# First stage of a fused transformer kernel: a new order of every engine's turn

**Profiler page.** One profiled execution on the slowest core, in us unless ns is written; L12 is line 12 of the kernel. 1 busy time (PEld: TensorE's weight loads), 2 busy tenths in 40 slices (PEclk: granted clock), 3 DMA queues, 4 the chain that ended last, 5 costly groups with the idle time before them and its releaser, 6 DMA issues. The chain is left out here.

```text
span 949.9 us, 24421 instructions
## 1 busy us (share of the span) xinstructions
PE 798.1 (84%) x7661; PEld 543.9 (57%) x7662; DVE 672.5 (71%) x2208; ACT 410.5 (43%) x1072; POOL 363.3 (38%) x388
## 2 busy tenths in 40 slices
PE   6788898889888988886449999488999999999985
PEld 5555566556555655564326666355666666666663
DVE  1767777677777767766643333448999999999984
ACT  3344444443444344433213233146565656566651
POOL 1134342443344433434200000146756566666630
PEclk9899999999999999998769999779999999999975
DMA  5252111011101110100021111100111111111100
GB/s 185 100 203 83 28 32 36 21 33 33 33 19 30 33 33 19 30 22 12 20 64 52 46 48 44 40 22 25 29 44 30 40 30 39 30 39 33 29 19 20
DMA packets 53946, 41.09 MB, mean 43 GB/s; under 512 B 6784, under 2 KB 51840, under 8 KB 53120
## 3 DMA queue, kind: packets, MB, share of 16 engines
q1 hardware_dynamic: 50544, 28.24, 10.2%
q10 hardware_dynamic: 1296, 7.91, 2.4%
q0 software_dynamic: 2048, 4.20, 1.4%
HBM read 28.26 MB, written 12.06 MB: 42 GB/s over the span
## 5 line engine op out<-in xcount | busy, mean ns | idle before, releaser
L174 ACT ACTIVATE n_log<-n_var 128x2 f32<-128x2 f32 (+2 forms) x74 | 15.1, 204 | 239.4 <-DVE n_var L197 239.4
L550 POOL TENSOR_TENSOR e<-e,row_max 128x1024 f32<-128x1024 f32 x32 | 60.7, 1897 | 138.8 <-DVE row_max L655 138.8
L1211 POOL TENSOR_TENSOR q_heads<-xq_t,head_scaled 128x512 f32<-128x512 f32 x64 | 66.9, 1066 | 82.8 <-ACT xq_t L1169 82.8
L1018 PEld LDWEIGHTS ps_c<-e_c,v_heads_c 64*64 64x64 f32 x2048 | 69.4, 140 | 29.1 <-issue 22.4
L1018 PE MATMUL ps_c<-e_c,v_heads_c 64*64 64x64 f32 x2048 | 82.4, 229 | 0.9 <-DVE v_heads_c L1264 0.9
L1218 POOL DMA_INDIRECT y_in<-mid_y,idx x32 | 31.3, 979 | 135.1 <-DVE idx L1232 130.2
L1040 PE MATMUL ps_c<-q_heads,xk_t 128*128 128x512 f32 x128 | 74.4, 669 | 2.1 <-POOL q_heads L1211 1.6
L363 PE MATMUL ps<-x_t,wqk 128*128 128x128 f32 x512 | 68.6, 290 | 6.3 <-DVE n_sum L647 5.5
L533 POOL TENSOR_TENSOR k_heads<-k_t,weights 128x1024 f32<-128x1024 f32 x32 | 60.5, 1891 | 17.8 <-ACT k_t L511 17.8
L363 PEld LDWEIGHTS ps<-x_t,wqk 128*128 128x128 f32 x512 | 62.8, 200 | 7.5 <-issue 5.9
L201 DVE SCALAR_TENSOR_TENSOR n_half<-n_guess 128x2 f32<-128x2 f32 (+2 forms) x74 | 51.9, 702 | 21.3 <-ACT n_guess L176 21.3
(11 more groups left out here) (202 smaller groups left out, 2043.4 us busy)
## 6 DMA issues: line engine op xcount, KB each, us to landing
ctx_t<-in_ctx_t SPq DMA_DIRECT2D x32, 128.0 KB, 2.3
w<-in_w ACTq DMA_DIRECT2D x2, 2048.0 KB, 8.1
mid_x<-x SPq DMA_DIRECT2D x64, 64.0 KB, 1.6
xs<-mid_sorted SPq DMA_DIRECT2D x40, 64.0 KB, 1.8
mid_y<-y SPq DMA_DIRECT2D x40, 64.0 KB, 1.6
x_t<-in_x_t SPq DMA_DIRECT2D x32, 64.0 KB, 1.8
x_nat<-in_x SPq DMA_DIRECT2D x32, 64.0 KB, 2.0
b<-in_b ACTq DMA_DIRECT2D x1, 2048.0 KB, 8.3
```

What stands on the lines that cost most here:

```text
L550: pool.tensor_tensor(e[t.m % 2][:, :, :], e[t.m % 2][:, :, :], spread(row_max[t.m % 2][:, :], 2, S), ALU.subtract).then_inc(sub_ready, 1)
L1018: mm = pe.matmul(mix_ps[b][half * S:(half + 1) * S, :], v_heads[rows, half, h * HALF * HD:(h + 1) * HALF * HD], e[t.m][rows, half * HALF + ...
L1211: pool.tensor_tensor(q_heads[:, r, :, :], spread(xq_t[:, r, :], 1, HALF), spread(head_scaled[:, :], 2, S), ALU.mult).then_inc(qexp_ready, 1)
```

**Starting point.**

- time, median of 3 runs: 953.71 us (952.39 to 957.67)
- span of the profiled execution: 949.9 us
- TensorE, VectorE, ScalarE, GpSimd busy over the span: 798.1, 672.5, 410.5, 363.3 us
- granted TensorE clock, first stage, 30-80 / 80-120 / 120-416 us: 0.93 / 0.96 / 0.97 of full speed
- TensorE busy, 30-80 / 80-120 / 120-416 / 416-475 us: 42.04 / 34.81 / 256.57 / 36.42 us
- one turn of TensorE, starts from 261.69 us on: g 261.69, v 263.67, transposes 266.95, st 267.97, q 268.99, v2 269.31, wo 269.76, logits 269.98, k 270.12, cross scores 270.52, transposes of e 271.54, av 272.56, mix 273.49, rank 274.59, next g 274.65
- VectorE, one each: e (read of the scores) 1.28 us, row_max 1.21, sim 0.69, v_heads 0.61 for two, x1 and x2 0.60 for two, 1/den and mixed 0.25 and 0.29, n_half 1.34, n_rstd 0.16
- GpSimd, one each: subtraction on e 1.90 us, k_heads 1.89, scatter 1.02, x1_plus 0.41

**Task.**

```python
x = layernorm(x + L0_attn(x))            # 64 sequences of 64 rows, 128 wide
x = layernorm(x + L0_xattn(ctx_1024, x, mask))
x = layernorm(x + L0_ffn(x))             # 8 experts, top 1
x = layernorm(x + L1_attn(x)); x = layernorm(x + L1_xattn(ctx_1024, x)); x = layernorm(x + L1_ffn(x))

# L0_attn, 8 heads of 128, causal, relu in place of softmax:
Q, K, V = einsum(x, Wq), einsum(x, Wk), einsum(x, Wv)
head_out = einsum('bhnm,bhmv->bnv', where(causal, relu(Q @ K.T), 0) / n, V);  return x + head_out
# L0_xattn, 16 heads of 8:
kv = ctx @ W_kv + b_kv;  q = x @ W_q + b_q
attn = softmax(where(mask == 0, -1e20, q @ k.T / sqrt(8)));  return (attn @ v) @ W_o + b_o
# L0_ffn: logits = x @ w_gate + b_gate; each row goes to the expert of its largest logit
```

**Patch.** In a turn, TensorE does g and v, then k, then st, and only then the three transposes; v2, av, q, wo and the logits follow, then the transposes of e (second half first), the cross scores, the mix and the ranks. The context is loaded once per tile (`ctx_p`, 64 KB) instead of doubled (`ctx_t`, 128 KB); v2 is made with the columns of `x0_wv` sorted by parity of the head, even heads in the first 64 partitions and odd heads in the last 64. k has a place of its own in bank 1, the mix moves from bank 4 to bank 3, and k_heads has two buffers and is expanded one turn earlier. VectorE does both sums and the norm's statistics before the read of the scores, the rest of the norm and the division behind it, row_max after that, and the row numbers in the same turn as the router. The loops run 37 turns instead of 38 (GpSimd keeps 38). In the diff the removed order is left out, as the kernel above shows it.

```diff
+def upto(j, lag):
...
+    n = j.n - lag + 1 if isinstance(j.n, int) else UNROLL * j.q + (j.m - lag + 1)
+    return min(max(n, 0), j.tiles) if isinstance(n, int) else n
...
-        k_heads = new("k_heads", [P, HALF, P])
...
-        v2_ps = ps[:, 1, 0:PER * D]
+        v2_ps, k_ps = ps[:, 1, 0:P], ps[:, 1, 2 * P:3 * P]
-        mix_ps = ps[:, 4, 0:2 * VW].rearrange("p (g n) -> p g n", g=2)
+        mix_ps = ps[:, 3, 0:2 * VW].rearrange("p (g n) -> p g n", g=2)
-        q_ps = k_ps = ps[:, 6, 0:P]
+        q_ps = ps[:, 6, 0:P]
...
+                    sp.dma_start(ctx_t[t.m][:, :], plane(io.ctx_p, t.n)).then_inc(x_loaded[t.m], 16)
...
-                    sp.dma_start(ctx_t[t.m][:, :, :, :].rearrange("p b c n -> p (b c n)"),
-                                 plane(io.ctx_t, t.n)).then_inc(x_loaded[t.m], 16)
...
+            run_turns(sp, step, 5, ahead=4)
...
+            def scores_may_start(j):
+                if t := j.tile(2):
+                    pe.wait_ge(kexp_ready, t.n + 1)
+                    wait(pe, s_read, t.n)
+                    pe.wait_ge(qt_ready, t.n + 1)
             def step(j):
                 if t := j.tile(1):
                     pe.wait_ge(x_loaded[t.m], 48 * (t.q + 1))
                     wait(pe, attn_added, t.n)
...
+                        if h == AH // 2:
+                            wait(pe, vexp_ready, 2 * upto(j, 4))
                         mm = pe.matmul(g_ps[:, h * P:(h + 1) * P], wqk[:, h * D:(h + 1) * D], x_t[t.m][:, :],
...
                             mm.then_inc(g_done, 1)
+                wait(pe, et_ready, 2 * upto(j, 4))
+                if not j.tile(1):
+                    wait(pe, mixed_ready, upto(j, 4))
                 if t := j.tile(1):
...
+                        if b == 1:
+                            wait(pe, mixed_ready, upto(j, 4))
...
                             mm = pe.matmul(v_ps[k * S:(k + 1) * S, b * 512:(b + 1) * 512], x_t[t.m][:, b * S:(b + 1) * S],
...
                         mm.then_inc(v_done, 1)
...
                     pe.wait_ge(g_ready, 2 * t.n + 2)
+                    pe.matmul(k_ps, w("x0_wk"), ctx_t[t.m][:, :], start=True, stop=True).then_inc(k_done, 1)
...
                             mm = pe.matmul(st_ps[k * S:(k + 1) * S, 4 * b:4 * b + 4, :], x_t[t.m][:, b * S:(b + 1) * S],
...
                     mm.then_inc(st_done, 1)
...
+                wait(pe, qt_ready, upto(j, 3))
...
+                    if t := j.tile(lag):
+                        pe.wait_ge(ready, t.n + 1)
+                        mm = pe.transpose(turned_ps[:, k * P:(k + 1) * P], src[t.m % len(src)][:, :], ident)
...
+                    mm.then_inc(turned_done, 1)
                 if t := j.tile(3):
+                    if j.tile(1):
+                        pe.wait_ge(kt_ready, upto(j, 1))
+                    else:
+                        wait(pe, vexp_ready, 2 * t.n)
...
+                            mm = pe.matmul(v2_ps[r * S:(r + 1) * S, b * S:(b + 1) * S], ctx_t[t.m][:, b * S:(b + 1) * S],
...
                 if t := j.tile(1):
                     pe.wait_ge(sim_ready, t.n + 1)
                             mm = pe.matmul(z_ps[b * S:(b + 1) * S, :], sim[:, 4 * b + c, :],
...
                     mm.then_inc(av_done, 1)
+                if j.tile(2) or j.tile(4) or j.tile(5):
+                    pe.wait_ge(turned_ready, j.n - 1)
+                if t := j.tile(2):
+                    pe.matmul(q_ps, w("x0_wq"), turned_t[:, 0:P], start=True, stop=True).then_inc(q_done, 1)
+                if j.tile(4) or j.tile(5):
+                    wait(pe, xattn_added, upto(j, 5))
+                    wait(pe, base_added, upto(j, 6))
+                    if t := j.tile(4):
+                        mm = pe.matmul(wo_ps, turned_t[:, P:2 * P], w("x0_wo"), start=True, stop=True)
+                    if t := j.tile(5):
+                        mm = pe.matmul(lg_ps, turned_t[:, 2 * P:3 * P], w("gate_w"), start=True, stop=True)
+                    mm.then_inc(side_done, 1)
                 if t := j.tile(3):
+                    pe.wait_ge(e_ready, t.n + 1)
...
+                    for half in (1, 0):
+                        if half == 0:
+                            scores_may_start(j)
...
+                            mm = pe.transpose(v_ps[:, c * P:(c + 1) * P], e_flat[:, c * P:(c + 1) * P], ident)
+                        mm.then_inc(et_done, 1)
+                if t := j.tile(2):
+                    if not j.tile(3):
+                        scores_may_start(j)
...
+                            mm = pe.matmul(s_ps[b * S:(b + 1) * S, r, :], q_t[r * S:(r + 1) * S, b * S:(b + 1) * S],
...
+                    mm.then_inc(s_done, 1)
+                if t := j.tile(3):
                     pe.wait_ge(vexp_ready, 2 * t.n + 2)
...
+                    for half in (1, 0):
+                        pe.wait_ge(et_ready, 2 * t.n + 2 - half)
...
+                                mm = pe.matmul(mix_ps[b * S:(b + 1) * S, half, :], e_t[:, c, b * S:(b + 1) * S],
...
                 if t := j.tile(5):
                     pe.wait_ge(chosen_ready, t.n + 1)
...
+                    wait(pe, xattn_added, upto(j, 4))
                     pe.matmul(rank_ps, before_b[:, :], chosen[:, :], start=True, stop=True)
                     pe.matmul(total_ps, ones_b[:, :], chosen[:, :], start=True, stop=True).then_inc(rank_done, 1)
...
+            run_turns(pe, step, 5, ahead=4)
...
                         act.wait_ge(g_done, 2 * t.n + c + 1)
...
+                    keep_v(t, 0)
+                    act.wait_ge(k_done, t.n + 1)
+                    wait(act, kexp_ready, t.n)
+                    act.activation(k_t[:, :], k_ps, ACT.Identity, bias=w("x0_bk")).then_inc(kt_ready, 1)
+                    keep_v(t, 1)
...
+                    act.wait_ge(turned_done, j.n - 1)
...
+                    act.activation(turned_t[:, r], turned_ps[:, r], ACT.Copy).then_inc(turned_ready, 1)
                 if t := j.tile(3):
                     act.wait_ge(sub_ready, t.n + 1)
                     act.activation(e[t.m % 2][:, :, :], e[t.m % 2][:, :, :], ACT.Exp).then_inc(e_ready, 1)
...
                 if t := j.tile(2):
                     act.wait_ge(q_done, t.n + 1)
                     act.activation(q_t[:, :], q_ps, ACT.Identity, bias=bq_scaled[:, 0:1],
                                    scale=HD ** -0.5).then_inc(qt_ready, 1)
...
                 if t := j.tile(3):
...
+                    for half in (1, 0):
+                        act.wait_ge(et_done, 2 * t.n + 2 - half)
+                        act.activation(e_t[:, 4 * half:4 * half + 4, :].rearrange("p h n -> p (h n)"),
...
                 if j.tile(1) or j.tile(4):
                     norm_scalar(act, norm, j.n, 0 if j.tile(1) else 1, 2 if j.tile(4) else 1)
...
+            run_turns(act, step, 5, ahead=4)
...
             def step(j):
...
                 if t := j.tile(6):
                     pool.wait_ge(row_ready, t.n + 1)
                 if t := j.tile(2):
                     wait(pool, xattn_added, t.n - UNROLL + 1)
                     pool.tensor_tensor(x1_plus[t.m][:, :], x1[t.m % 2][:, :], w("x0_bo"), ALU.add).then_inc(x1p_ready, 1)
                 if t := j.tile(6):
...
                     pool.indirect_dma_start(io.sorted, bass.IndirectOffsetOnAxis(ap=row_i[t.m][:, 0:1], axis=0),
                                             x2[t.m][:, :], None).then_inc(scattered[t.m], 16)
+                if t := j.tile(1):
+                    pool.wait_ge(kt_ready, t.n + 1)
+                    wait(pool, s_done, t.n - 1)
+                    pool.tensor_tensor(k_heads[t.m % 2][:, :, :], spread(k_t[:, :], 1, HALF),
...
                 if t := j.tile(5):
...
             def step(j):
...
                 if t := j.tile(1):
                     dve.wait_ge(st_done, t.n + 1)
                     dve.scalar_tensor_tensor(sim[:, :, :], st_ps, 0.0, spread(w("causal"), 1, AH), ALU.max,
                                              ALU.mult).then_inc(sim_ready, 1)
...
                 if t := j.tile(3):
                     dve.wait_ge(v2_done, t.n + 1)
                     wait(dve, avx_done, t.n)
                     value_half(0)
                     value_half(1)
+                if t := j.tile(1):
+                    dve.wait_ge(av_done, t.n + 1)
...
+                                             ALU.add).then_inc(attn_added, 1)
+                if j.tile(4) or j.tile(5):
+                    dve.wait_ge(side_done, j.n - 3)
+                if t := j.tile(4):
+                    dve.wait_ge(x1p_ready, t.n + 1)
+                    dve.tensor_tensor(norm.sum[1][:, :], wo_ps, x1_plus[t.m][:, :], ALU.add).then_inc(xattn_added, 1)
+                if t := j.tile(5):
...
+                    dve.tensor_tensor(lg[t.m][:, :], lg_ps, w("gate_b"), ALU.add).then_inc(lg_read, 1)
+                if t := j.tile(1):
...
+                    last = dve.bn_stats(norm.stats[:, 0, :], norm.sum[0][:, :])
...
+                if t := j.tile(4):
...
```

(157 more changed lines are left out.)

81 lines of the change are left out of this document (21 added, 60 removed).

**After the run.** The edit saved 7.8% of the run time.

The kernel after takes 879.29 us (median of 4 runs, 877.98 to 881.23) beside 954.28 us before: a ratio of 0.9221, 95% interval 0.9193 to 0.9249, 75 us less. The profiled execution went from 949.9 to 877.7 us.

What follows compares the result with a forecast made beforehand. It took TensorE's own work, about 11.4 us a turn, as nearly unchanged, with VectorE becoming the tighter engine: 953.7 - 46 (shorter turns) + 8 (lower clock) - 2 (one turn fewer) is about 913 us, range 897 to 938.

Steps and rivals of the forecast that it cites:

- Both waits ahead of the transposes go: TensorE's first stage: mixed needs 3.1 us after the scores end, TensorE has 4.2 us of other work, so neither wait remains.
- GpSimd's part in the norm: Layer norm on VectorE: n_half takes 1.34 us, ending with k_heads, n_var 1.24 beside the subtraction; no separate gain given.
- The clock: TensorE's denser first stage may be granted a lower clock: two hundredths of 11.4 us over 32 turns, some 8 us back.
- The turn's length: First stage: a turn falls from 13.2 to 11.75 us, 1.45 us less; 32 turns give 46 us.
- the added tenths: VectorE's small copies after row_max run beside GpSimd's subtraction (1.9 us) and hold up sim by some tenths of a us.
- The sum: Whole kernel: 953.7 - 46 + 8 - 2 is about 913 us.
- The turn fewer at the end: End of the loop: one turn fewer gives 2 us.
- The way to a slower kernel: VectorE's chain from logits to max, stretched 2 us over the slack by GpSimd: 13.7 us turns, 970 us; slower 0.06.

**Why the prediction was right in direction and wrong in size.**

- **Main cause.** A turn of before closed a loop through two engines. TensorE's three transposes waited for the norm and for the division of the softmax (mixed), and these stood on VectorE behind the read of cross scores (e) that hung on the same transposes. VectorE's new order opens it: the norm's sums and statistics run before the scores are there, so from the start of e to the end of mixed it takes 2.9 us instead of 8.8, and mixed ends 2.0 us after g begins instead of 5.9. The transposes, which had waited 38.8 us in all over 120 to 416 us, no longer wait. The turn falls to TensorE's own work, 11.12 us, and the mean of 31 turns from 13.44 to 11.16 us; that is 70.8 of the 72.2 us between the profiled executions. With VectorE's old order in the new kernel it took 1024.15 us, part of which belongs to the new places in PSUM, where mixed now holds up v; with the transposes back in their old place in the new kernel 884.06 us; with k_heads (k expanded by head on GpSimd) late again in the new kernel 881.1 us. VectorE's new order alone in the old kernel was not tried.
- **Both waits ahead of the transposes go** (forecast): right. mixed was forecast 3.1 us behind the scores; by the trace 3.2 us pass from the end of the scores at 253.17 to the end of mixed at 256.35, and TensorE doesn't wait for it.
- **GpSimd's part in the norm** (the forecast saw n_half and n_var, two small steps of the norm, lengthened by it) was read rightly but given no price. In the kernel before, with k_heads alone expanded early, n_half fell from 1.34 to 0.16 us, the turn from 13.2 to 12.02 us and the time to 902.67 us. That is another cut in the same loop: once VectorE's order has opened it, it pays nothing measurable.
- **The clock, the larger of the two steps that failed.** The forecast took the denser stage to be granted a lower clock and gave back 8 us (its own factors, 0.02 x 11.4 x 32, give 7.3). It went the other way: 0.96 before and 1.00 after over 120 to 360 us. Before, TensorE had eight stretches of 3 to 4 us at half the clock in the last 27 turns (the attention scores st took 1.88 us in one, in place of 1.08). They made the mean turn 13.62 us where the undisturbed one was 13.2: 0.42 x 27 = 11 us gained instead of 8 lost, 19 us between the two. The 0.97 that the forecast started from was the mean of full clock and such stretches. The early k_heads alone brought the clock to 1.00 as well.
- **The turn's length, the other step that failed.** The forecast put a turn at 11.75 us: 11.4 us of TensorE's work and some tenths for sim (VectorE's relu and mask of the attention scores) held up by GpSimd. Over the last 27 turns it was 11.21 us, 0.54 x 27 = 15 us less in all. The work was 11.3 before (12.96 us from g to g, less 1.34 and 0.36 of waits), so the larger part of the miss is the added tenths: TensorE's waits for sim came to 1.6 us in 22 turns. The stretch itself is there (rows8c, a small step of the router, takes 1.90 us beside GpSimd's subtraction, 0.17 before), but VectorE waits for TensorE later in the turn and takes it up there.
- **The sum.** The forecast of 913 us, without the 8 us of clock, less the 11 and the 15 us, is 879 us, beside 879.29 measured; the terms are read to about a microsecond each, so the close match is in part luck. The turn fewer at the end, put at 2 us, shows as 3.5: from the last sim to the first work of the experts it is 53.6 us before and 50.1 after. The stages behind took 4.2 us longer, which hides it; their cause stays open.
- **The way to a slower kernel**, VectorE's chain stretched until TensorE waits for sim: the stretch came, the wait did not, but for those 1.6 us.

**What to carry to other kernels.**

When two engines wait for each other round a loop of turns, write the loop down with the durations of the rows and look for what stands in it without belonging there. n_half on the loop was worth its whole 1.18 us in every turn. The piece of 1.0 us on TensorE moved out of it (st ahead of the transposes) brought only 0.6, as shorter waits came in its place. Several cuts in one loop don't add up: 51.6 us for the early k_heads alone and nothing measurable on top of VectorE's new order. And before a lower clock is put down to dense work, look at the granted clock microsecond by microsecond: here the kernel whose TensorE was busiest had 1.00, and the kernel before, with more waits, had the stretches at half speed. That is where they stood, not what causes them: undisturbed turns had much the same waits, and a gap of 0.8 to 1.3 us in a turn of the new kernel left the clock at 1.00.

**What the runs showed of the hardware.**

Three small VectorE instructions lasted until the GpSimd instruction beside them ended. Of the same size and form, n_half took 1.34 us beside k_heads and 0.15 or 0.16 alone, n_var 1.24 us beside the subtraction and 0.16 alone, rows8c 1.90 beside the subtraction and 0.17 alone. The read of the scores from PSUM (e, 1.28 us) and the norm's statistics (bn_stats) were not held. The subtraction that n_var, begun at 262.94, ends with in the kernel before:

```profile
262.26 1.90 POOL L550 TENSOR_TENSOR e<-e,row_max 128x1024 f32<-128x1024 f32 x1 [3.55 <-DVE row_max L655]
```

In the Trainium skill, the page "SBUF — State Buffer", section "Who interferes with whom", says that a VectorE instruction with two SBUF inputs contends with a GpSimd instruction that reads SBUF, that tensor_scalar can in its two-port modes, and that one with at most one SBUF input outside of those modes does not. The trace agrees: n_half (1.34 us) and rows8c (1.90) have two SBUF inputs, n_var (1.24) is a tensor_scalar, whose mode no row names, and e, which keeps its 1.28 us beside k_heads, has one of its two inputs in PSUM.

Over 120 to 360 us the granted clock was 0.96 in the kernel before and with st moved ahead, 0.92 with VectorE's order put back, and 1.00 in the kernel after, with the early k_heads, with k_heads late again, with the transposes back and with a gap of 0.8 to 1.3 us in a turn. With st moved ahead in the old kernel no single wait was over 0.6 us and the stretches at 0.50 still came. So in these runs the length of one gap did not decide it; what does is left open.
